# On-chip picking of attention operands, spread maxima and GpSimd quantisation in a two-layer block on eight cores

### Which function is being tuned?

```python
xn = layernorm(x)                              # per batch 1024 tokens x 512
q = rope(xn @ wq.T)   # 32 heads of 16
k = rope(xn @ wk.T)   # 8 heads of 16, each serves 4 query heads
v = xn @ wv.T
y = softmax(causal(q @ k.T / 4)) @ v;  s = y @ wo.T
def absmean_quant(w):
    scale = mean(abs(w))
    return sign(w) * (abs(w) >= 0.7 * scale)
h = gelu(xn @ absmean_quant(w1).T + b1)        # w1 2048 x 512
g = silu(h @ absmean_quant(w2).T + b2)         # w2 512 x 2048
x = x + s * g
```

### Which lines change?

K is projected a second time with its halves swapped, so that one 128-row unit holds both. The rotated halves stay on chip: matmuls with 0/1 matrices ("picks", f16, exact) put the rows where the score matmuls want them, two groups of heads to a tile, and ScalarE and VectorE copy them out. Q is laid out by token tiles from the start, which serves both the maxima and the scores. The V projection moves into feed-forward steps 2 and 5, the maxima of the first half are spread over steps 1 to 12, the pieces share a ring of four buffers, and GpSimd quantises three of the four pieces of the second matrix, 12 chunks of 128x512 with three instructions each, six of them in the projections' block and six after steps 0, 1, 3, 5, 7 and 9. The semaphores of the first layer are no longer cleared with a barrier before the second: those of the experts are cleared by GpSimd at the start of linear attention, and new ones are used after.

```diff
+STAGE_RING = 4
+IN_PROJECTIONS = 7
+DOWN_EARLY = 6
+DOWN_LAST = 3
...
-    sp.dma_start(m.stage[w][:, k], m.ternary[w * PIECES + k]).then_inc(m.staged[n], 16)
+    if n >= STAGE_RING:
+        if w:
+            sp.wait_ge(m.down_quantised, DC * (k - STAGE_RING // 2 + 1))
+        else:
+            sp.wait_ge(m.up_quantised, k - STAGE_RING // 2 + 1)
+    sp.dma_start(m.stage[:, n % STAGE_RING], m.ternary[w * PIECES + k]).then_inc(m.staged[n], 16)
...
+            nc.clear_and_free_semaphores(m.past)
...
+def quantise_down(pool, m, n):
+    k, c = divmod(n, DC)
+    to = m.w2[:, n, :]
+    weight = m.stage[:, (2 * k + 1) % STAGE_RING, c]
+    above = m.above[:, n % 2, :]
+    pool.wait_ge(m.staged[2 * k + 1], 16)
+    pool.tensor_scalar(to, weight, m.thr[:, 1, 1:2], None, ALU.is_le)
+    pool.tensor_scalar(above, weight, m.thr[:, 0, 1:2], None, ALU.is_ge).then_inc(m.below[1], 1)
+    pool.wait_ge(m.below[1], n + 1)
+    ins = pool.tensor_tensor(to, above, to, ALU.subtract)
+    ins.then_inc(m.down_quantised, 1)
...
+                act.activation(half[:, n, 0, :], rot[:, n % 2, :], ACT.Copy).then_inc(hi_done, 1)
+            for n in range(KP):
+                act.wait_ge(picked, n + 1)
+                act.activation(k_kept_at(n), m.bank[:, n % RING, :], ACT.Identity, bias=m.k_units[:, 0:1]).then_inc(k_kept, 1)
+            act.wait_ge(zeroed, 2)
+            for n in range(2 * QB):
+                act.wait_ge(picked, KP + n + 1)
+                act.activation(q_kept_at(n, 0), q_picked(n, 0), ACT.Copy).then_inc(q_kept[0], 1)
...
+                if n < K_UNITS:
+                    tok = slice(n * TT, (n + 1) * TT)
+                    dve.tensor_tensor(x1[:, b, :], m.bank[:, 2 * n, :], m.cos1[:, tok], ALU.mult)
+                    dve.tensor_tensor(x2[:, b, :], m.bank[:, 2 * n + 1, :], m.sin1[:, tok], ALU.mult).then_inc(mults, 1)
+                    dve.wait_ge(mults, n + 1)
+                    dve.tensor_tensor(rot[:, b, :], x1[:, b, :], x2[:, b, :], ALU.add).then_inc(turned, 1)
+                else:
+                    at = m.bank[:, 2 + n, :].rearrange("p (a t) -> p a t", a=2)
+                    two = lambda x: x[:, b, :].rearrange("p (a t) -> p a t", a=2)
+                    every = lambda x: x[:, :].unsqueeze(1).broadcast_to([P, 2, QN])
+                    dve.tensor_tensor(two(x1), at, every(m.cosq), ALU.mult)
+                    dve.tensor_tensor(two(x2), at, every(m.sinq), ALU.mult).then_inc(mults, 1)
+                    dve.wait_ge(mults, n + 1)
+                    dve.wait_ge(lo_done, n - 1)
+                    dve.tensor_tensor(two(rot)[:, 0], two(x1)[:, 0], two(x2)[:, 1], ALU.subtract)
+                    dve.tensor_tensor(two(rot)[:, 1], two(x1)[:, 1], two(x2)[:, 0], ALU.add).then_inc(turned, 1)
+            def low(n):
+                dve.wait_ge(hi_done, n + 1)
+                dve.tensor_tensor(half[:, n, 1, :], rot[:, n % 2, :], half[:, n, 0, :], ALU.subtract).then_inc(lo_done, 1)
...
             quantise(dve, m, 0)
             for n in range(UN):
-                quantise(dve, m, n + 1)
                 turn(n)
-            for n in range(UN + 1, EARLY):
-                quantise(dve, m, n)
+                low(n)
+            quantise(dve, m, 1)
+            dve.wait_ge(zeroed, 2)
+            for n in range(2 * QB):
+                dve.wait_ge(picked, KP + n + 1)
+                dve.tensor_copy(q_kept_at(n, 1), q_picked(n, 1)).then_inc(q_kept[1], 1)
...
+            q = m.qs[:, :, :, :, :].rearrange("p (g b) r h q -> p b g (r h q)", b=2)
+            for b in range(2):
+                pool.memset(q[(1 - b) * ROWS:(2 - b) * ROWS, b], 0.0).then_inc(zeroed, 1)
+            pool.wait_ge(zeroed, 2)
+            for n in range(DOWN_EARLY):
+                quantise_down(pool, m, n)
...
+            def pick_k(n):
+                u, pair = divmod(n, PAIRS)
+                pe.wait_ge(lo_done, u + 1)
+                free_after(pe, n)
+                for a in range(2):
+                    mm = pe.matmul(m.bank[:, n % RING, :], m.picks[:, 2 * pair + a, :], half[:, u, a, :],
+                                   start=(a == 0), stop=(a == 1))
+                mm.then_inc(picked, 1)
...
+            def pick_q(n):
+                u, rest = divmod(n, QB)
+                pair, s = divmod(rest, 2)
+                pe.wait_ge(lo_done, K_UNITS + u + 1)
+                free_after(pe, KP + n)
                 for i in range(2):
-                    for c in range(DC):
-                        if n == 0 and i == 0:
-                            pe.wait_ge(w_low, c + 1)
-                        ws = slice(at + i * rows, at + (i + 1) * rows)
-                        xs = (m.xh, m.xl) if kind == "k" else (m.xqh, m.xql)
-                        x_hi, x_lo = (x[:, c, u * TT:(u + 1) * TT] if kind == "k" else x[:, c, :] for x in xs)
-                        mm = split_product(pe, m.bank[0:rows, 2 * (n % 2) + i, 0:cols], w_hi[:, c, ws], w_lo[:, c, ws],
-                                           x_hi, x_lo, c == 0, c == DC - 1)
+                    at = 2 * PAIRS + 4 * (pair * REP + 2 * s + i)
+                    for a in range(2):
+                        for odd in range(2):
+                            mm = pe.matmul(m.bank[:, (KP + n) % RING, i * QN:(i + 1) * QN], m.picks[:, at + 2 * a + odd, :],
+                                           half[:, K_UNITS + u, a, odd * QN:(odd + 1) * QN],
+                                           start=(a == 0 and odd == 0), stop=(a == 1 and odd == 1))
+                mm.then_inc(picked, 1)
...
+            for n in range(K_UNITS):
+                tok = slice(n * TT, (n + 1) * TT)
+                xs = (m.xh[:, :, tok], m.xl[:, :, tok])
+                for i in range(2):
+                    mm = project(2 * n + i, slice(0, TT), K_AT + i * P, xs, n == 0 and i == 0)
                 mm.then_inc(proj, 1)
+            pe.wait_ge(own_copied, 2)
+            for u in range(2):
+                for i in range(2):
+                    mm = project(4 + u, slice(i * QN, (i + 1) * QN), 2 * P * u + i * P, (m.xqh, m.xql))
+                mm.then_inc(proj, 1)
+            pe.wait_ge(m.picks_loaded, 16)
+            for n in range(KP):
+                if n < RING:
+                    pe.wait_ge(mults, K_UNITS)
+                pick_k(n)
+            for n in range(2 * QB):
+                pick_q(n)
...
-    ALONE, JOINED_AT, HANDED_AT = 6, 8, 13
+    JOINED_AT, HANDED_AT = 1, 13
+    QUANTISED_AT = (0, 3)
+    DOWN_AT = (0, 1, 3, 5, 7, 9)
+    LAST_AT = (8,)
+    VALUES_AT = (2, 5)
...
-            sp.dma_start(flat(ks[STACK:ROWS]), m.d["units"].partition_broadcast(HD)).then_inc(m.rows_set, 16)
-            sp.dma_start(flat(qs[STACK:ROWS]), m.d["zeros"].partition_broadcast(HD)).then_inc(m.rows_set, 16)
-            for slot, (qp, kp) in enumerate(SLOTS):
-                for i in range(2):
-                    at = slot * HD + i * HH
-                    sp.dma_start(ks[at:at + HH], m.k_dram[kp, i].rearrange("(h i) n -> i h n", i=HH)).then_inc(q_loaded, 16)
-                    sp.dma_start(qs[at:at + HH], m.q_dram[qp, i].rearrange("(h i) n -> i h n", i=HH)).then_inc(q_loaded, 16)
-            sp.dma_start(far[:, :, :], m.d["far"]).then_inc(q_loaded, 16)
+            sp.dma_start(far[:, :, :], m.d["far"]).then_inc(far_loaded, 16)
             sp.dma_start(b2[:, :], m.d["b2"].partition_broadcast(P)).then_inc(b2_loaded, 16)
+            for n in range(IN_PROJECTIONS, 2 * PIECES):
+                load_ternary(sp, m, n)
...
+                if f in DOWN_AT:
+                    quantise_down(pool, m, DOWN_EARLY + DOWN_AT.index(f))
...
-            for n in range(EARLY, 2 * PIECES):
-                quantise(dve, m, n)
-            for x in (qs[ROWS:P], ks[ROWS:P], qt[32:ROWS], qt[ROWS:P]):
-                dve.memset(x, 0.0).then_inc(zeroed, 1)
-            dve.wait_ge(zeroed, 4)
-            dve.wait_ge(q_loaded, LOADS * 16)
-            for g in range(HKV):
-                dve.tensor_copy(qt[0:STACK, g].rearrange("p r (h q) -> p h r q", h=REP),
-                                qs[0:STACK, g * REP:(g + 1) * REP, :].rearrange("p h (r q) -> p h r q", q=QT)
-                                ).then_inc(q_sorted, 1)
-            for u in range(HALF_U):
-                largest(u)
-            dve.wait_ge(max_done, HALF_U)
-            join_maxima(dve, m, 0)
-            low_maxima(dve, m, 0, TURN)
-            for u in range(HALF_U, HALF_U + LEAD):
-                largest(u)
+            for f in range(FC):
+                if f == HANDED_AT:
+                    dve.wait_ge(max_done, HALF_U)
+                    join_maxima(dve, m, 0)
+                    low_maxima(dve, m, 0, TURN)
+                if f in QUANTISED_AT:
+                    quantise(dve, m, 2 + QUANTISED_AT.index(f))
+                if f in LAST_AT:
+                    quantise_last(dve, m, DOWN_LAST + LAST_AT.index(f))
+                for side in range(2):
```

(166 more changed lines are left out.)

104 lines of the change are left out of this document (31 added, 73 removed).

### Where does the old version spend its time?

One profiled execution on the slowest core, in us unless ns is written; L12 is line 12 of the kernel. 1 busy time (PEld: TensorE's weight loads), 2 busy tenths in 40 slices (PEclk: granted clock), 3 DMA queues, 4 the chain that ended last, 5 costly groups with the idle time before them and its releaser, 6 DMA issues. The chain is left out here.

```text
span 721.1 us, 11535 instructions; the slowest of 8 cores (712.1 to 721.1 us)
## 1 busy us (share of the span) xinstructions
PE 570.5 (79%) x4397; PEld 355.6 (49%) x4397; DVE 506.6 (70%) x744; ACT 339.0 (47%) x446; POOL 295.8 (41%) x223
## 2 busy tenths in 40 slices
PE   0599889999999999945899888770690627869996
PEld 0477436777777777712455444440470314434443
DVE  5599873799987878712599788863897656867413
ACT  1543335889777767600345444452501311145772
POOL 0344272633465641016158999963348311100000
PEclk9879989999999999978899999965596677989998
DMA  8495064999999999349035554532961571010000
GB/s 238 154 280 193 2 187 119 302 298 329 315 321 317 328 322 335 125 102 265 3 113 179 160 159 154 161 127 55 318 240 39 77 82 27 1 62 2 3 2 31
DMA packets 47598, 117.66 MB, mean 163 GB/s; under 512 B 8219, under 2 KB 11931, under 8 KB 43152
## 3 DMA queue, kind: packets, MB, share of 16 engines
q1 hardware_dynamic: 38576, 91.21, 41.6%
q0 software_dynamic: 8960, 25.63, 11.7%
HBM read 99.56 MB, written 20.48 MB: 166 GB/s over the span
## 5 line engine op out<-in xcount | busy, mean ns | idle before, releaser
L661 POOL DMA_INDIRECT ex_xg<-rows_scratch,m_tokens x64 | 97.5, 1524 | 100.6 <-PE bank L812 78.5
L751 DVE SCALAR_TENSOR_TENSOR ex_wl<-m_ex_stage,ex_wh 128x2048 f16<-128x2048 f32 x32 | 73.5, 2296 | 20.6 <-ACT ex_wh L682 12.1
L62 PE MATMUL bank<-ex_xT,ex_wh 128*128 128x256 f16 x256 | 69.8, 273 | 0.0
L63 PE MATMUL bank<-ex_xT,ex_wl 128*128 128x256 f16 x256 | 69.8, 273 | 0.0
L61 PE MATMUL bank<-ex_xT,ex_wh 128*128 128x256 f16 x256 | 69.8, 273 | 0.0
L996 POOL DMA_INDIRECT la_parts<-y_scratch,m_slots x48 | 60.0, 1249 | 14.0 <-issue 13.3
L682 ACT ACTIVATE ex_wh<-m_ex_stage 128x2048 f16<-128x2048 f32 x32 | 60.9, 1902 | 4.1 <-PEq L230 4.1
L1658 DVE TENSOR_REDUCE m_mx<-bank 128x1 f32<-128x512 f32 (+2 forms) x96 | 48.1, 551 | 16.7 <-PE bank L1760 13.4
L61 PE MATMUL bank<-m_la_parts,m_xhl 128*128 128x512 f16 x96 | 38.4, 400 | 17.3 <-POOL la_v L1025 10.0
L1635 ACT ACTIVATE m_stage<-bank 128x1024 f32<-128x1024 f32 (+3 forms) x64 | 40.9, 649 | 22.1 <-PE bank L1779 14.8
L61 PE MATMUL bank<-ex_wh,ex_hh 128*128 128x512 f16 x128 | 48.5, 379 | 0.0
(11 more groups left out here) (285 smaller groups left out, 1543.5 us busy)
## 6 DMA issues: line engine op xcount, KB each, us to landing
m_ex_stage<-in_WE SPq DMA_DIRECT2D x34, 1024.0 KB
y_scratch<-ex_y SPq DMA_DIRECT2D x32, 512.0 KB
m_x<-in_x SPq DMA_DIRECT2D x16, 256.0 KB, 3.9
la_side<-in_w1T SPq DMA_DIRECT2D x8, 512.0 KB, 6.2
la_side<-in_w2T SPq DMA_DIRECT2D x8, 512.0 KB, 6.3
m_stage<-in_w1T SPq DMA_DIRECT2D x4, 1024.0 KB, 13.7
m_stage<-in_w2T SPq DMA_DIRECT2D x4, 1024.0 KB, 15.0
rows_scratch<-ln_xt SPq DMA_DIRECT2D x8, 256.0 KB, 2.2
```

What stands on the lines that cost most here:

```text
L62: pe.matmul(out, w_hi, x_lo, start=False, stop=False, **kw)
L63: return pe.matmul(out, w_lo, x_hi, start=False, stop=stop, **kw)
L661: pool.indirect_dma_start(xg[:, t % XR, :], None, m.rows_dram, bass.IndirectOffsetOnAxis(ap=m.tokens[:, at:at + 1], axis=0), **bound).then ...
L751: dve.scalar_tensor_tensor(wl[:, i % WR, :], stage[:, i % SR, :], WS, wh[:, i % WR, :], ALU.mult, ALU.subtract).then_inc(w_lo, 1)
```

### What were the times without the change?

| | us |
|---|---|
| median of 3 runs | 724.01 (722.06 to 741.67) |
| profiled execution, its time | 722.92 |
| its span (slowest core, number 6) | 721.1 |
| last work of the first layer ends, second layer norm begins | 493.9, 499.5 |
| projections' block begins (first ScalarE instruction) | 516.4 |
| block of attention and feed-forward begins | 563.3 |
| four memsets of VectorE | 573.0 to 589.5 |
| first and last of the first 48 maxima | 604.1 to 628.9 |
| GpSimd subtraction of feed-forward step 12, made during step 11 | 619.2 |
| busy PE, DVE, ACT, POOL | 570.5 (79%), 506.6 (70%), 339.0 (47%), 295.8 (41%) |

### Faster or slower?

The edit saved 2.5% of the run time.

The kernel takes 705.68 us (median of 5 runs, 704.42 to 729.31) against 725.05 us before: a ratio of 0.9746, interval 0.9718 to 0.9774. It is faster, by 19.4 us, where 32 were forecast.

A forecast was written before the change was run, and what follows sets the result against it. No single engine was taken to bound the second attention's preparation; TensorE and VectorE, 38 us each, were to pace the feed-forward stretch. Savings of 1 + 8 + 22.6 = 31.6 gave 692 us from 724, range 680 to 705 (8 in 10).

The forecast's parts named there:

- Projections: Second attention's K and Q matmuls, rotations and picks: next block opens at 555.5 instead of 563.3, 8 us saved.
- TensorE's work: Feed-forward up to step 13: 22.2 us, six more steps at 1.75 and the values' 5.3, 38 in all.
- Feed-forward's block: Second layer's feed-forward up to step 13: 43 us instead of 65.6, so 22.6 saved.
- GpSimd's passes: 36 passes at 1.15 us, the time of a quiet 512-column subtraction, hidden behind the feed-forward's TensorE and VectorE work.
- the waits: Feed-forward up to step 13: TensorE and VectorE waiting now and then, plus ScalarE's table, bring 38 us to 43.
- VectorE's work: Feed-forward up to step 13: 24.8 us of maxima and three quantisations of about 4.4, also 38.
- the 43: Forecast us for feed-forward up to step 13: 38 of work, plus mutual waits and ScalarE's table.
- the adverse case: GpSimd's passes cost 2.8 us each, ending past 633 with the subtractions; kernel about 735 us, thought unlikely.
- The boundary with its clear: Boundary at 493.9 us, before the second layer: loses its clear and one barrier, about 3 us saved.
- the clear within linear attention: Semaphore clear moved into linear attention: costs about 2 us.
- The tail: The kernel's end, after the feed-forward stretch up to step 13: stays at 92 us.

### Why was the prediction right in direction and wrong in size?

The forecast was 692 us, with 680 to 705 as its range, and faster by over 2% at 0.94. The kernel took 705.68 us, faster by 2.5% and just outside the range.

- **The main cause of the gain.** Queries and keys stay on chip, so the first row maximum comes 8.7 us after the feed-forward's block opens instead of 40.9, and maxima run beside steps 1 to 12. With only the maxima put back to steps 8 to 12, the feed-forward's block up to their join took 67.1 us instead of 56.2, longer than the 65.7 before the change (core 0; on the mean of cores 0 to 3 68.0, 56.1 and 65.4), and the kernel was 1.2% faster than the one before (729.23 against 738.26 us) where the change as made is 2.5% faster. The other part, 6.9 us, is in the projections; that share is read from the two traces, no experiment took it apart.
- **Projections: right.** Forecast was a block of 39 us, from the pace of the K and Q matmuls, the rotations and the copies out of PSUM. It took 40.1, against 47.0. The hole of 15 us in TensorE's work, left by rotations that went through GpSimd behind a quantisation, now holds 11.5 us of work.
- **Feed-forward's block: the step that failed.** It was put at 43 us: 38 us of work each for TensorE and VectorE, 5 for waits, and GpSimd's passes hidden behind this. It took 56.2 on core 0, and TensorE was busy 44.3 of them and idle 11.9. So two terms were too small: TensorE's work by 6.3 us and the waits by 6.9. VectorE's work, 36.7 us, was sized fairly.
- **TensorE's work.** Its 38 us were 22.2 for a window of 27 us of the kernel before, read as seven steps and all 48 maxima, six more steps at 1.75, and 5.3 for the V projection (which took 5.7). The window holds five steps: its matmuls on core 6 are 80 for the maxima, 40 for up products, at 8 a step, and 22 for down products, at 4 a step.

```profile
L1758 PE MATMUL bank<-m_ks,m_xhl 128*128 128x512 f16 (+3 forms) x48 | 13.2, 330 | 3.5 <-DVE m_mx L1658 3.2
L1760 PE MATMUL bank<-m_far 128*128 128x128 f16 x32 | 6.9, 219 | 0.0
L1730 PE MATMUL bank<-m_xqh,m_w 128*128 128x256 f16 x20 | 5.0, 286 | 0.0
...
L1739 PE MATMUL bank<-m_w,tf_hh 128*128 128x512 f16 x11 | 4.4, 402 | 0.0
```

With eight further steps instead of six the sum is 22.2 + 14 + 5.3 = 41.5 us. The other 2.8 were not taken apart; some of them stand where the granted clock was lower, as from 585 to 590 us (0.73, after stops of 2.26 and 1.50 us), where a 256-column matmul took 0.42 us instead of 0.27.
- **The waits.** The engines stand in one chain in program order. VectorE's quantisations, 3.6 to 4.7 us each, go ahead of its maxima; TensorE, whose program has the maxima between up and down products and only three banks for them, then stops; afterwards VectorE waits for it (19 us in all). GpSimd's chunk goes ahead of the next step's subtraction, for which the down product waits (6.4 us). On the mean of cores 0 to 3 the block took 56.1 us as changed, 44.0 with all quantising left out of it, 50.2 with only GpSimd's in it and 53.8 with only VectorE's. So quantising costs 12.1 us there.
- **Luck in the 43.** The 44.0 us without quantising come close to the forecast 43, but not by its sum: on core 0 they are 42.4 us of TensorE's work and 2.5 of waiting, where 38 and 5 had been put.
- **GpSimd's passes: mis-sized.** They were put at 1.15 us; a chunk of three takes 1.56 + 1.56 + 1.15 us undisturbed and 5.1 on average. Still, they were the smaller part: with those of the block left out it shortened by 3.4 us on core 0 and 2.3 on the mean of four cores, against 6.8 and 5.9 for VectorE's quantisations.
- **Contention was seen, and left out of the sum.** The trace before had a 512-column subtraction at 2.77 us beside VectorE's quantisations, used only for the adverse case. In the changed kernel a 0.67 us subtraction took up to 2.71 us there, and never over 0.672 in the runs without GpSimd's or without VectorE's quantising in the block. The Trainium skill, "SBUF — State Buffer", section "Who interferes with whom", says that a VectorE instruction with two SBUF inputs contends with a GpSimd instruction that reads SBUF, and that the port pair which the two engines share is an exclusive lock. The trace agrees: the second of two subtractions at 583.14 ended at 587.46, just after VectorE's two-input pass (584.30 to 586.94).
- **Boundary and tail.** The boundary with its clear was put at a gain of 3 us, less 2 for the clear within linear attention. It gave 2.1, and the 2 cannot be seen: that stage took 171.5 us on core 0 against 171.6. But it differs by up to 2 us between cores 0 to 3 of the trace before, so a cost of that size is not ruled out. The tail was to stay at 92 us and fell from 92.0 to 90.1; why was not tried, and the same code took 90.1 to 92.2 us on cores 0 to 3 of the edited kernels.
- **The adverse case** (735 us, were every pass to take 2.8 us) did not come.

### What carries over to other kernels?

Busy sums of each engine bound a stage only from below. Where several engines run in program order with two or three buffers between them, a long instruction that is itself off the path (here a 4 us quantisation) can cost much of its length when it stands ahead of a short one that others wait for. Leaving out 12.3 us of VectorE's quantising saved 5.9 us while GpSimd's chunks were there and 9.8 without them, although every engine had slack. Delays of this kind cover each other in part, so removing one at a time shows less than their sum: 8.2 us against 12.1 here. And when a busy sum is scaled from a window of a trace, count the matmuls in the window to see how many steps it holds. When work is moved to GpSimd, time its operation in the form it will have and beside what VectorE then does; six chunks put back on VectorE gave about the same total (ratios 0.974 and 0.975, on two chips).

### What did the runs show of the hardware?

- A GpSimd compare of 128x512 from f32 to f16 took 1.56 us undisturbed, a subtraction of the same size 1.15, and the compare up to 3.60 beside VectorE's quantisation (at 533.55 us, VectorE's two-input pass running from 532.60 to 535.72).
- It goes both ways: VectorE's compare of 128x2048 took 1.28 us with GpSimd's chunks left out, 2.04 in the changed kernel, at the same place of its program (the last piece). This compare reads one tensor.
- TensorE's granted clock was 0.50 (1.2 GHz, the lower of its two levels) in the first 7.9 us of the block with no quantising in it, and 26 matmuls were busy 6.5 us there; from 560 us on it was 1.00.
